# The first dense layer of samples 0 to 511 moved ahead of the last block products, its operands split in the last two quads, context rows stacked in one matmul pass

## The chip, the cores and the metric

The kernel runs on one NeuronCore of a Trainium2 chip. The metric is device time in microseconds (us) of one execution; lower is better. The engines named below are PE (TensorE matmuls; PEld are its weight loads), DVE (VectorE), ACT (ScalarE), POOL (GpSimd) and SP (the queue that issues most transfers).

## What is computed

1024 samples look up 40 rows of 16 numbers (the 40 fields). A three-layer interaction network works on them, and a small dense network follows:

```python
e = jnp.stack([tbl_m[ids[:, m]] for m in range(40)], axis=1)      # (1024, 40, 16)
x = e
for k in (k0, k1, k2):                                            # k0 (128, 40, 40), k1 and k2 (128, 128, 40)
    x = jnp.einsum('bhd,bmd,ohm->bod', x, e, k)
    outputs.append(jnp.sum(x, axis=-1))                           # three times (1024, 128)
z = jnp.concatenate(outputs, axis=1)                              # (1024, 384)
h = jnp.concatenate([z, dense_ctx], axis=1)                       # (1024, 400)
h = jnp.maximum(h @ W_top1 + b_top1, 0.0)                         # 400 -> 512
h = jnp.maximum(h @ W_top2 + b_top2, 0.0)                         # 512 -> 256
y = h @ W_top3                                                    # 256 -> 1
```

Everything is float32. Where the kernel wants a fast matmul in that precision, it splits each operand into a high part (a cast to float32r) and a low part (the rest), and adds three products: high by high, low by high, high by low.

## The kernel before

**Blocks.** The 16 numbers of a sample's field lie side by side, so that a quad of 32 samples has 512 columns, and there are 32 quads. Each quad is four blocks of 128 columns (8 samples), 128 blocks in all. Of a block, the second interaction layer is 10 chunks of 512 columns, three matmuls each (L526 to L528, called layer2). A chunk goes one of two ways. An A chunk goes into one of two banks y_act, ACT scales it into one of eight buffers `scaled` with four instructions (L648), and POOL adds the scaled chunks of a block together (L468). A V chunk goes into one of three banks y_dve, and DVE scales and accumulates it with four instructions (L771), starting from POOL's sum. `slots()` writes the order of A and V chunks by hand: every A chunk is multiplied seven chunks ahead of its block's V chunks. The last two blocks have 6 and 7 A chunks, so that block 127, in place of ten chunks, has only three V chunks left for its own slots.

**Merge, gram, third layer.** DVE merges a block's sums into x2 (L783). Every two blocks PE makes a gram (L543): x2 against the block-diagonal `ebd`, in the banks g_ps and x1_ps; ACT copies both into G (L660). The third layer (L557, 40 float32 matmuls, two records each) runs over a party of blocks: parties are 32, 32, 32, 16 and 16 blocks. All but the last party's third layer are cut up between later chunks; that of the last one (128 samples) follows the last gram and waits for G.

**Dense layers.** They came last. The weights w1, w2 and the context inputs were loaded after the first layer of the last quad but one, into `rotated[0]`, whose rows are free by then. ACT cast each operand to its high part (L705, L712), DVE subtracted to get the low part (L827), and PE worked through `JOBS`: a job is one 128-row output slice of one layer for one half (512 samples). The order was layer one of half 0 (4 jobs), layer two of half 0 (2), layer one of half 1 (4), layer three of half 0 (1), layer two (2) and three (1) of half 1. A job of layer one has 12 matmuls: three products for each of the three z parts and three for the 16 context rows. ACT applies bias and relu (L723), DVE splits the result (L833, L835). Everything ran behind the last third layer.

**Order and waits.** The instructions of each engine are written out in the order of the slots, and each engine does its own in order. What stands behind a waiting instruction on its engine waits too. PE may write the bank of A chunk i+2 only when ACT has read chunk i, and that of V chunk i+3 only when DVE has read chunk i.

Of the kernel before, what the change touches and what calls it, by code (L numbers as in the profile page):

```python
# [119 lines left out]
GB = 2  # L120
# [44 lines left out]
def cin_tower(nc, e_rows, e_half, dense_t, ids, base, table, w1, b1, w2, b2, w3, k0_first, k0_second, k1_t, k2_t, out):  # L165
# [5 lines left out]
    with ExitStack() as ctx:  # L171
# [24 lines left out]
        scaled, scaled_late = shared("scaled", [P, RING, QC])  # L196
# [8 lines left out]
        G = sb("G", [P, M1, PARTY * BB])  # L205
        k1_raw = G[:].rearrange("p m b -> p (m b)")[:, 0:M * P]
# [7 lines left out]
        w1d = late[0:DC, 3 * H1 + F1 * H2:4 * H1 + F1 * H2]  # L214
        dense = late[0:DC, 4 * H1 + F1 * H2:4 * H1 + F1 * H2 + B]
# [5 lines left out]
        def mlp_operands(k1_part):  # L221
            sizes = (3 * H1, F1 * H2, F2, H1, B)
            ends = [sum(sizes[:n + 1]) for n in range(len(sizes))]
            rows = (P, P, P, DC, DC)
            return [k1_part[0:p, end - size:end] for p, size, end in zip(rows, sizes, ends)]

        operands = [w1z_flat, w2_flat, w3s[:], w1d, dense]
        operands_hi, operands_lo = mlp_operands(k1h), mlp_operands(k1l)

        def pieces(buffer):  # L230
            return [buffer[:, first:first + QC] for first in range(0, buffer.shape[1], QC)]

        free = [*pieces(rotated_late[:].rearrange("p g c -> p (g c)")), x1h[0][:], x1h[1][:], x1l[0][:], x1l[1][:],
                *pieces(scaled_late[:].rearrange("p r c -> p (r c)")), *pieces(k2_late[:])]
        z_hi, z_lo = ([free[6 * half + 3 * part:6 * half + 3 * part + 3] for half in range(2)] for part in range(2))
        h_hi, h_lo = ([free[12 + 6 * part:12 + 6 * part + F1], free[12 + 6 * part + F1:12 + 6 * part + F1 + F2]]
                      for part in range(2))
        G_flat = G[:].rearrange("p m b -> p (m b)")
# [14 lines left out]
        mlp_banks = [*y_act, *y_dve, x1_ps, f_ps]  # L253
# [13 lines left out]
        pool_const, ids_ready, sum_step = sem("pool_const"), sem("ids_ready"), sem("sum_step")  # L267

# [7 lines left out]
            sem("scaled_ready"), sem("g_out"), sem("z_out"), sem("mlp_out"), sem("split_high"))  # L276

# [40 lines left out]
        LATE = 7 * 16  # L318
# [25 lines left out]
        def _(sp):  # L344
# [76 lines left out]
        SPLITS_OF_HALF = (len(operands_hi) + 3, len(operands_hi) + 6)  # L421

        @block.gpsimd
        def _(pool):
# [45 lines left out]
            for i, (b, a) in enumerate(A_LIST):  # L470
                for q in range(GATHERS_AT[i - 1] if i else 0, GATHERS_AT[i]):
                    gather(2 + q // EACH, q % EACH)
                if a > 0:
                    add_chunk(i)

        @block.tensor
        def _(pe):
# [70 lines left out]
            def layer3(i, first_field, end_field):  # L548
# [339 lines left out]
```

## Time and profile before

| | |
|---|---|
| median of 3 runs | 1303.62 us (1301.01 to 1304.93) |
| the profiled execution's own time | 1300.99 us |
| its span in the profile | 1299.3 us |
| PE busy | 1259.5 us (97%) |
| DVE, ACT, POOL busy | 1014.6, 869.1, 970.1 us |

The span is the stretch that the profile covers; 1.7 us of the execution's own time lie outside it. Times in rows count from the span's start. A busy PE is not PE at its peak: its matmuls overlap in the records, and the distance from one start to the next is what one costs.

### The profile page before, as it was taken

The page shows a single profiled execution, that of the slowest core. Times are in us where ns is not written, and L with a number is a line of the kernel's source. Part 1 is how long each engine was busy: PE and PEld are TensorE (multiplying, and loading weights), DVE is VectorE, ACT ScalarE, POOL GpSimd, SP SyncE. Part 2 cuts the span into 40 slices and gives each one's busy share as a digit, 9 for nine tenths or more (in the row PEclk, how much of TensorE's full clock was granted, in tenths as well). Part 3 has the DMA queues.
Part 4 walks back from the last instruction along what each step waited for, and adds up shares of the span by engine and source line. Part 5 has one row for each costly group of instructions (what it writes and reads, how often), then busy time and mean ns, then how long its engine had stood idle before and what let it go on. Part 6 is the DMA issues. An engine that isn't in the chain of part 4 may idle for free.

```text
span 1299.3 us, 20745 instructions
## 1 busy us (share of the span) xinstructions
PE 1259.5 (97%) x5498; PEld 939.3 (72%) x5498; DVE 1014.6 (78%) x2940; ACT 869.1 (67%) x2839; POOL 970.1 (75%) x842
## 2 busy tenths in 40 slices
PE   2999999999999999999999999999999999999978
PEld 1676777777787777777787777777777777877766
DVE  4888888888758888888847888888856888678843
ACT  4666777777547777777747777777745777577832
POOL 7878898888758888888847888888856888655700
PEclk9999999999999999999999999999999999999989
DMA  6423632222321222333321333332213332220100
GB/s 177 100 66 85 171 71 47 50 63 66 70 69 32 52 63 67 70 70 70 70 54 18 70 71 70 70 67 66 50 31 69 71 68 55 41 49 3 45 1 1
DMA packets 130175, 81.17 MB, mean 62 GB/s; under 512 B 91192, under 2 KB 98872, under 8 KB 129929
## 3 DMA queue, kind: packets, MB, share of 16 engines
q1 hardware_dynamic: 119666, 77.08, 24.6%
q0 software_dynamic: 10240, 2.64, 2.8%
q8 instruction: 44, 0.72, 0.2%
q14 instruction: 75, 0.61, 0.2%
q10 hardware_dynamic: 150, 0.12, 0.0%
HBM read 73.23 MB, written 3.94 MB: 59 GB/s over the span
## 4 chain that ended last, share of the span: by engine, by line
PE 90%; POOL 3%; DVE 2%; DMA 2%; issue 1%; ACT 1%; SPq 0%; POOLq 0%; ACTq 0%; DVEq 0%
PE x_ps L505 14%; PE y_dve L526 11%; PE y_dve L527 11%; PE y_act L526 11%; PE y_dve L528 10%; PE y_act L527 10%; PE y_act L528 10%; PE g_ps L557 6%; PE g_ps L543 3%; POOL e L428 2%; POOL partial L468 1%; DVE partial L771 1%; DMA rotated<-e_rows 1%; PE x_ps L543 1%; DVE x L783 1%
## 5 line engine op out<-in xcount | busy, mean ns | idle before, releaser
L648 ACT ACTIVATE scaled<-y_act,ec 128x128 f32<-128x128 f32 x2556 | 731.9, 372 | 368.1 <-PE y_act L528 367.1
L771 DVE SCALAR_TENSOR_TENSOR partial<-y_dve,ec,partial 128x128 f32<-128x128 f32 x2544 | 699.2, 339 | 226.2 <-PE y_dve L528 207.4
L468 POOL TENSOR_TENSOR partial<-partial,scaled 128x512 f32<-128x512 f32 x383 | 495.7, 1294 | 99.3 <-ACT scaled L648 72.7
L428 POOL DMA_INDIRECT e<-in_table,ids_all x320 | 306.6, 958 | 56.4 <-issue 23.3
L526 PE MATMUL y_dve<-k1h,x1h 128*128 128x512 f32 x641 | 324.3, 506 | 1.2 <-DVE x1l L744 1.0
L526 PE MATMUL y_act<-k1h,x1h 128*128 128x512 f32 x639 | 282.4, 442 | 1.2 <-issue 1.2
L527 PE MATMUL y_dve<-k1l,x1h 128*128 128x512 f32 x641 | 251.3, 392 | 0.0
L528 PE MATMUL y_dve<-k1h,x1l 128*128 128x512 f32 x641 | 250.2, 390 | 0.0
L527 PE MATMUL y_act<-k1l,x1h 128*128 128x512 f32 x639 | 249.8, 391 | 0.0
L528 PE MATMUL y_act<-k1h,x1l 128*128 128x512 f32 x639 | 249.1, 390 | 0.0
L468 POOL TENSOR_TENSOR partial<-scaled 128x512 f32<-128x512 f32 x128 | 165.7, 1294 | 109.3 <-ACT scaled L648 101.6
L505 PE MATMUL x_ps<-rotated,k0s 120*128 120x512 f32 (+1 forms) x462 | 230.4, 583 | 2.0 <-DVE rotated L739 2.0
L526 PEld LDWEIGHTS y_dve<-k1h,x1h 128*128 128x128 f32 x641 | 120.2, 188 | 70.2 <-DVE partial L771 36.1
L527 PEld LDWEIGHTS y_dve<-k1l,x1h 128*128 128x128 f32 x641 | 120.9, 189 | 51.7 <-issue 36.3
L526 PEld LDWEIGHTS y_act<-k1h,x1h 128*128 128x128 f32 x639 | 120.0, 188 | 42.5 <-issue 16.8
L527 PEld LDWEIGHTS y_act<-k1l,x1h 128*128 128x128 f32 x639 | 120.2, 188 | 37.9 <-issue 15.6
L739 DVE TENSOR_TENSOR rotated<-f_ps,rotated 120x1024 f32<-120x1024 f32 (+2 forms) x132 | 138.1, 1048 | 8.1 <-ACT f_ps L619 5.2
L783 DVE TENSOR_REDUCE x<-partial 128x128 f32<-128x512 f32 (+1 forms) x128 | 140.1, 1094 | 0.0
L528 PEld LDWEIGHTS y_dve<-k1h,x1l 128*128 128x128 f32 x641 | 120.4, 188 | 26.5
L528 PEld LDWEIGHTS y_act<-k1h,x1l 128*128 128x128 f32 x639 | 120.0, 188 | 26.7
L505 PEld LDWEIGHTS x_ps<-rotated,k0s 120*128 120x128 f32 x462 | 88.5, 192 | 22.2 <-DVE rotated L739 1.7
L557 PE MATMUL g_ps<-G,k 128*128 128x256 f32 (+1 forms) x400 | 81.1, 345 | 2.5 <-ACT G L660 1.6
(137 smaller groups left out, 638.0 us busy)
## 6 DMA issues: line engine op xcount, KB each, us to landing
rotated<-e_rows SPq DMA_DIRECT2D x93, 560.0 KB
rotated<-e_rows SPq DMA_DIRECT2D x93, 80.0 KB
e<-in_table,ids_all POOLq DMA_INDIRECT x320, 6.4
ebd<-ec SPq DMA_DIRECT2D x256, 10.0 KB
G<-in_k_t SPq DMA_DIRECT2D x5, 512.0 KB, 5.5
k<-in_k_t SPq DMA_DIRECT2D x1, 2560.0 KB, 16.2
e_rows<-e SPq DMA_DIRECT2D x31, 80.0 KB, 2.4
e_rows<-e SPq DMA_DIRECT2D x31, 40.0 KB, 2.8
```

The source lines that it names most:

```text
L428: pool.indirect_dma_start(e[n % 3][:, g * D:(g + 1) * D], None, table, bass.IndirectOffsetOnAxis(ap=ids_all[:, n, g:g + 1], axis=0))\
L468: nc.gpsimd.tensor_tensor(into, first, scaled[:, i % RING, :], ALU.add).then_inc(sum_step, 1)
L505: nc.tensor.matmul(x1_ps[:, at:at + cols], k0s[:, g, :], rotated[n % 2][0:GP, g, at:at + cols], start=(g == 0), stop=(g == GROUPS - 1)).th ...
L526: nc.tensor.matmul(dst[:], hi, k1h[:, cols], start=True, stop=False)
L527: nc.tensor.matmul(dst[:], hi, k1l[:, cols], start=False, stop=False)
L528: nc.tensor.matmul(dst[:], lo, k1h[:, cols], start=False, stop=True).then_inc(ready, 1)
L543: ins = nc.tensor.matmul(bank[:, i * HB * M1:(i + 1) * HB * M1], x2[b % (2 * GB)][rows, :], ebd[b // JB % 2][rows, b % JB, samples, :].rea ...
L557: ins = nc.tensor.matmul(g_ps[:, 0:samples], k2[:, m * P:(m + 1) * P], G[:, m, 0:samples], start=(m == 0), stop=(m == M - 1))
L648: ins = nc.scalar.activation(scaled[:, i % RING, k * P:(k + 1) * P], y_act[i % YA][:, k * P:(k + 1) * P], ACT.Copy, scale=ec[n % 4][:, j, ...
L739: nc.vector.tensor_tensor(rows, own, rows, ALU.mult).then_inc(pair_ready, 1)
L771: nc.vector.scalar_tensor_tensor(out=into, in0=y_dve[i % YD][:, k * P:(k + 1) * P], scalar=ec[n % 4][:, j, m:m + 1], in1=into if c else su ...
L783: nc.vector.tensor_reduce(x2[b % (2 * GB)][:], terms.rearrange("p k o -> p o k"), AX.X, ALU.add)\
```

## The change

Five things are changed together.

1. **Order of the dense jobs on PE.** Three of the four layer-one jobs of half 0 are written ahead of the last gram, the fourth between that gram and the last third layer. The rest follows the third layer, and layer two of half 1 now stands ahead of layer three of half 0.
2. **Splits inside the blocks.** The six casts (ACT) and six subtractions (DVE) that these jobs need are written into slots of the blocks 121 to 125. The casts and subtractions of the other operands stand between the relus.
3. **Context rows stacked.** The 16 context rows of w1 and of the inputs are loaded three times, at partitions 0, 32 and 64 of a buffer that POOL clears first (one memset of 128x1536). High parts stay at partitions 0 and at one more place, the low part is formed at the third, so that one matmul over 128 rows gives the three products. A layer-one job has 10 matmuls in place of 12; SP issues six small loads in place of two.
4. **Buffers.** The high and low parts, relu results and G are laid out anew: the last two parties use the first half of G, the second half holds splits. Dense jobs cycle over six banks, f_ps first.
5. **Copies of z.** The copy of the second z part out of G is a step of its own (`take_z2`), so that half 1's second z part can be split while the third layer still runs.

```diff
+            if (b, a) == (BLOCKS - JB - 2, 0):
+                pool.wait_ge(l1_step, GROUPS * (len(UNITS) - 1))
+                nc.gpsimd.memset(context, 0.0).then_inc(context_cleared, 1)
...
-            sp.dma_start(w1d, w1[3 * P:3 * P + DC, :]).then_inc(late_in, 16)
             sp.dma_start(w2s, w2.rearrange("(k p) n -> p k n", p=P)).then_inc(late_in, 16)
-            sp.dma_start(dense, dense_t).then_inc(late_in, 16)
+            sp.wait_ge(context_cleared, 1)
+            for rows in CONTEXT_ROWS:
+                sp.dma_start(w1d[rows, :], w1[3 * P:3 * P + DC, :]).then_inc(late_in, 16)
+                sp.dma_start(dense[rows, :], dense_t).then_inc(late_in, 16)
...
+        SPLITS = [*((z[i][:, 0:QC], z_hi[0][i], z_lo[0][i]) for i in range(3)), (w1z_flat, w1z_hi, w1z_lo),
+                  (w1d, w1d_split, None), (dense, dense_split, None), (w2_flat, w2_hi, w2_lo), (w3s[:], w3_hi, w3_lo),
+                  *((z[i][:, QC:2 * QC], z_hi[1][i], z_lo[1][i]) for i in range(3))]
+        SPLITS_AT = {(BLOCKS - 7, 4): 0, (BLOCKS - 7, 7): 1, (BLOCKS - 6, 4): 2, (BLOCKS - 4, 4): 3, (BLOCKS - 4, 8): 4,
+                     (BLOCKS - 3, 4): 5}
...
+                    if (b, u) in SPLITS_AT:
+                        split(SPLITS_AT[b, u])
...
+            def split(n):
+                if n == 3:
+                    act.wait_ge(l1_step, GROUPS * len(UNITS))
+                    act.wait_ge(late_in, LATE)
+                source, hi, lo = SPLITS[n]
+                nc.scalar.copy(hi, source).then_inc(split_high, 1)
...
+            def split(n):
+                source, hi, lo = SPLITS[n]
+                dve.wait_ge(split_high, n + 1)
+                if lo is None:
+                    rows = CONTEXT_ROWS[1 if hi is w1d_split else 2]
+                    source, hi = source[rows, :], hi[rows, :]
+                    lo = hi
+                nc.vector.tensor_tensor(lo, source, hi.bitcast(F32), ALU.subtract).then_inc(split_low, 1)
...
+            for done in range(JOBS_FIRST):
+                dense_layer(done)
+            gram(GRAMS - 1)
+            for done in range(JOBS_FIRST, JOBS_NEXT):
+                dense_layer(done)
+            layer3(len(PARTIES) - 1, 0, M)
+            for done in range(JOBS_NEXT, len(JOBS)):
+                dense_layer(done)
...
+            for done in range(JOBS_FIRST):
+                take_layer(done)
+                split(6 + done)
+            take_gram(GRAMS - 1)
+            take_z2(len(PARTIES) - 1)
+            for done in range(JOBS_FIRST, JOBS_NEXT):
+                take_layer(done)
```

The last piece is ACT's; DVE has the same order of relu splits and operand splits behind its last merge. PE's `dense_layer` is the old loop body with one context matmul at the head of a layer-one job.

On PE, at the end of the blocks, before the change: the last gram (L543, ebd and x2), the third layer (L557, G and k2) and the first matmuls of the first dense job.

```order
L543 MATMUL g_ps<-ebd,x 128x164
L543 MATMUL x_ps<-ebd,x 128x164
L557 MATMUL g_ps<-G,k 128x128 x40
L607 MATMUL y_act<-rotated_late,k1h 128x512
L608 MATMUL y_act<-rotated_late,k1l 128x512
L609 MATMUL y_act<-rotated_late,k1h 128x512
```

The same place after the change: the end of the third dense job, the last gram (now L568), the fourth job (L622 is the context matmul), the third layer (now L582) and the first matmuls of layer two.

```order
L637 MATMUL y_act<-G_late,rotated_late 128x512
L638 MATMUL y_act<-G_late,rotated_late 128x512
L568 MATMUL g_ps<-ebd,x 128x164
L568 MATMUL x_ps<-ebd,x 128x164
L622 MATMUL y_dve<-G_late 128x512
L636 MATMUL y_dve<-G_late,rotated_late 128x512
L637 MATMUL y_dve<-G_late,rotated_late 128x512
L638 MATMUL y_dve<-G_late,rotated_late 128x512
...
L582 MATMUL g_ps<-G,k 128x128 x40
L636 MATMUL y_dve<-k1l,k1h 128x512
```

Forty matmuls of layer one now stand ahead of the third layer, thirty of them ahead of the last gram.

On ACT, in the blocks 122 to 127 before the change (four L648 are one A chunk, the two L660 are a gram's copies):

```order
L648 ACTIVATE scaled<-y_act,ec 128x128 x40
L660 COPY G<-g_ps 128x2x4x41
L660 COPY G<-x_ps 128x2x4x41
L648 ACTIVATE scaled<-y_act,ec 128x128 x28
L660 COPY G<-g_ps 128x2x4x41
```

The same place after the change (L686 are the A chunks, L698 the gram's copies, L723 the casts), from block 124 on:

```order
L686 ACTIVATE scaled<-y_act,ec 128x128 x12
L723 CAST rotated_late<-rotated 128x1536
L686 ACTIVATE scaled<-y_act,ec 128x128 x8
L723 CAST G_late<-rotated 128x512
L686 ACTIVATE scaled<-y_act,ec 128x128 x12
L723 CAST G_late<-rotated 128x1024
L686 ACTIVATE scaled<-y_act,ec 128x128 x8
L698 COPY G<-g_ps 128x2x4x41
L698 COPY G<-x_ps 128x2x4x41
L686 ACTIVATE scaled<-y_act,ec 128x128 x28
```

Three casts stand between the last ten A chunks ahead of a gram; three more of 128x512 stand in the blocks 121 and 122.

On DVE, in the blocks 124 to 127 before the change (four L771 are one V chunk, L783 is a merge):

```order
L771 SCALAR_TENSOR_TENSOR partial<-y_dve,ec,partial 128x128 x20
L783 TENSOR_REDUCE x<-partial 128x128
L771 SCALAR_TENSOR_TENSOR partial<-y_dve,ec,partial 128x128 x16
L783 TENSOR_REDUCE x<-partial 128x128
L771 SCALAR_TENSOR_TENSOR partial<-y_dve,ec,partial 128x128 x8
```

The same place after the change (L833 are the V chunks, L845 the merges, L855 the subtractions):

```order
L833 SCALAR_TENSOR_TENSOR partial<-y_dve,ec,partial 128x128 x8
L855 TENSOR_TENSOR rotated_late<-rotated,rotated_late 128x1536
L833 SCALAR_TENSOR_TENSOR partial<-y_dve,ec,partial 128x128 x8
L855 TENSOR_TENSOR G_late<-rotated,G_late 16x512
L833 SCALAR_TENSOR_TENSOR partial<-y_dve,ec,partial 128x128 x4
L845 TENSOR_REDUCE x<-partial 128x128
L833 SCALAR_TENSOR_TENSOR partial<-y_dve,ec,partial 128x128 x8
L855 TENSOR_TENSOR G_late<-rotated,G_late 16x1024
L833 SCALAR_TENSOR_TENSOR partial<-y_dve,ec,partial 128x128 x12
```

Each subtraction waits for the cast of the same operand, with the V chunks of its block behind it.

## Rows read from the trace of the kernel before

**Rows 1.** The page's chain that ended last: shares of the span by engine.

```profile
PE 90%; POOL 3%; DVE 2%; DMA 2%; issue 1%; ACT 1%; SPq 0%; POOLq 0%; ACTq 0%; DVEq 0%
```

**Rows 2.** Stretches: us, then PE, PEld, DVE, ACT, POOL busy, granted clock, DMA share, GB/s.

```profile
1212.00:1228.00 16.00, 16.00 (x76) 12.95 (x75) 13.86 (x48) 13.85 (x47) 11.68 (x9) 1.00 0.01 2
...
1236.30:1239.00 2.70, 0.07 (x2) 0.00 (x0) 1.33 (x5) 1.27 (x2) 1.17 (x1) 1.00 0.00 0
1239.00:1242.90 3.90, 0.00 (x1) 0.01 (x1) 3.81 (x10) 0.00 (x0) 0.00 (x0) 0.55 0.00 0
1242.90:1249.30 6.40, 5.04 (x25) 4.63 (x26) 2.26 (x2) 4.89 (x7) 0.00 (x0) 0.50 0.00 0
```

**Rows 3.** Timeline, end of POOL's and DVE's block work: start, us, engine, line, [idle before].

```profile
1229.02 1.30 POOL L468 TENSOR_TENSOR partial<-scaled 128x512 f32<-128x512 f32 x1 [2.09 <-ACT scaled L648]
1230.46 7.01 POOL L468 TENSOR_TENSOR partial<-partial,scaled 128x512 f32<-128x512 f32 x5
...
1237.67 1.13 DVE L771 SCALAR_TENSOR_TENSOR partial<-y_dve,ec,partial 128x128 f32<-128x128 f32 x4 [4.48 <-POOL partial L468]
...
1241.82 1.02 DVE L783 TENSOR_REDUCE x<-partial 128x128 f32<-128x512 f32 x1
```

**Rows 4.** Timeline of PE: the last gram and the last third layer.

```profile
1242.90 0.64 PE L543 MATMUL g_ps<-ebd,x 64*128 64x164 f32 x1 [6.52 <-DVE x L783]
...
1245.71 11.07 PE L557 MATMUL g_ps<-G,k 128*128 128x128 f32 x80 [1.35 <-ACT G L660]
```

**Rows 5.** Timeline of PE: starts of dense jobs, and the last ones.

```profile
1256.54 0.48 PE L607 MATMUL y_act<-rotated_late,k1h 128*128 128x512 f32 x1
...
1259.66 0.50 PE L607 MATMUL y_act<-rotated_late,k1h 128*128 128x512 f32 x1
...
1271.99 0.39 PE L607 MATMUL x_ps<-scaled_late,k1h 128*128 128x512 f32 x1
...
1274.71 0.39 PE L607 MATMUL f_ps<-rotated_late,k1h 128*128 128x512 f32 x1
...
1293.80 0.39 PE L609 MATMUL x_ps<-k_late,k1h 128*128 128x512 f32 x1
...
1296.15 0.39 PE L607 MATMUL f_ps<-scaled_late,k1h 128*1 128x512 f32 x1 [1.27 <-DVE k_late L835]
```

**Rows 6.** Timeline of PE: the same third-layer matmuls cut up between chunks, an earlier party.

```profile
1128.49 0.83 PE L557 MATMUL g_ps<-G,k 128*128 128x128 f32 x6
1129.85 0.83 PE L557 MATMUL g_ps<-G,k 128*128 128x128 f32 x6
```

**Rows 7.** Groups by line and shape, whole span: casts and a subtraction; busy us, mean ns.

```profile
L712 ACT CAST rotated_late<-z 128x512 fp32r<-128x512 f32 x5 | 2.8, 616 | 0.0
L705 ACT CAST k1h<-rotated 128x1536 fp32r<-128x1536 f32 x1 | 1.5, 1477 | 0.0
L827 DVE TENSOR_TENSOR k1l<-rotated,k1h 128x1536 fp32r<-128x1536 f32 x1 | 1.8, 1759 | 4.2 <-ACT k1h L705 4.2
```

**Rows 8.** Timeline of ACT, block 124: two neighbouring A chunks.

```profile
1214.58 1.15 ACT L648 ACTIVATE scaled<-y_act,ec 128x128 f32<-128x128 f32 x4 [0.22 <-PE y_act L528]
1215.94 1.15 ACT L648 ACTIVATE scaled<-y_act,ec 128x128 f32<-128x128 f32 x4 [0.21 <-PE y_act L528]
```

**Rows 9.** Transfers: size, median us from issue to landing; then SP's issue of the last load.

```profile
rotated<-in_dense_t SPq DMA_DIRECT2D x1, 64.0 KB, 5.7
b2s<-in_b SPq DMA_DIRECT2D x1, 1.0 KB, 15.1
...
1203.94 0.50 SPq L416 DMA_DIRECT2D rotated<-in_dense_t  x1
```

**Rows 10.** Timeline of POOL: a memset at the start; the first add of block 122.

```profile
0.85 0.20 POOL L433 MEMSET ident<- 128x128 f32 x1
...
1188.69 1.29 POOL L468 TENSOR_TENSOR partial<-scaled 128x512 f32<-128x512 f32 x1 [4.07 <-ACT scaled L648]
```

**Rows 11.** The page's groups: POOL's adds, mean ns of one.

```profile
L468 POOL TENSOR_TENSOR partial<-partial,scaled 128x512 f32<-128x512 f32 x383 | 495.7, 1294 | 99.3 <-ACT scaled L648 72.7
```

More of the change, by code:

```diff
@@ L213, in cin_tower @@
         w2s = late[:, 3 * H1:3 * H1 + F1 * H2].rearrange("p (k n) -> p k n", k=F1)
-        w1d = late[0:DC, 3 * H1 + F1 * H2:4 * H1 + F1 * H2]
-        dense = late[0:DC, 4 * H1 + F1 * H2:4 * H1 + F1 * H2 + B]
+        context = late[:, 3 * H1 + F1 * H2:4 * H1 + F1 * H2 + B]
+        w1d, dense = context[:, 0:H1], context[:, H1:H1 + B]
+        CONTEXT_ROWS = [slice(32 * k, 32 * k + DC) for k in range(3)]
         w1z_flat, w2_flat = late[:, 0:3 * H1], late[:, 3 * H1:3 * H1 + F1 * H2]
@@ L219, in cin_tower @@
         b2s = sb("b2s", [P, F2])
[L221 to L238, printed above, removed]
@@ L239, in cin_tower, with pieces @@
-        relu = [G_flat[:, (F1 + F2 + n) * QC:(F1 + F2 + n + 1) * QC] for n in range(3)]
+        rows_late = rotated_late[:].rearrange("p g c -> p (g c)")
+        G_half = G_late[:, M1 * TB * BB:2 * M1 * TB * BB]
+        def pieces(buffer, first, count):
+            return [buffer[:, k * QC:(k + 1) * QC] for k in range(first, first + count)]
+        w1z_hi, w1z_lo = rows_late[:, 0:3 * H1], rows_late[:, 3 * H1:6 * H1]
+        relu = [*pieces(rotated_odd[:].rearrange("p g c -> p (g c)"), 6, 2),
+                *pieces(G_all[:, M1 * TB * BB:2 * M1 * TB * BB], 9, 1)]
@@ new lines, in cin_tower @@
+        context_split = G_half[:, 6 * QC:9 * QC]
+        w1d_split, dense_split = context_split[:, 0:H1], context_split[:, H1:H1 + B]
+        w2_hi, w2_lo = k1h[:, 0:F1 * H2], k1h[:, 2 * QC:2 * QC + F1 * H2]
+        w3_hi, w3_lo = k1h[:, 4 * QC:4 * QC + F2], k1h[:, 4 * QC + F2:4 * QC + 2 * F2]
+        z_hi = [pieces(G_half, 0, 3), pieces(k1h, 5, 3)]
+        z_lo = [pieces(G_half, 3, 3), [*pieces(k1h, 8, 2), *pieces(k1l, 0, 1)]]
+        h_hi = {(half, 0): pieces(k1l, 1, F1) for half in range(2)}
@@ L240, in cin_tower @@
+        h_lo = {(half, 0): [*pieces(k1l, 1 + F1 + F2, 3), x1h[0][:]] for half in range(2)}
+        h_hi[0, 1], h_lo[0, 1] = pieces(k1l, 1 + F1, F2), [x1l[0][:], x1h[1][:]]
+        h_hi[1, 1], h_lo[1, 1] = pieces(k2_late, 0, F2), pieces(k2_late, F2, F2)
         hidden = (F1, F2, 1)
-        JOBS = [(half, layer, f) for half, layer in ((0, 0), (0, 1), (1, 0), (0, 2), (1, 1), (1, 2))
+        JOBS = [(half, layer, f) for half, layer in ((0, 0), (0, 1), (1, 0), (1, 1), (0, 2), (1, 2))
                 for f in range(hidden[layer])]
@@ L602, in _ @@
                                 wl[:, i * size + f * width:i * size + (f + 1) * width],
-                                h_hi[layer - 1][i], h_lo[layer - 1][i]) for i in range(hidden[layer - 1])]
+                                h_hi[half, layer - 1][i], h_lo[half, layer - 1][i]) for i in range(hidden[layer - 1])]
+                    pe.wait_ge(split_low, SPLIT_W2 if layer == 1 else SPLIT_W3)
                 for i, (wh_i, wl_i, in_hi, in_lo) in enumerate(factors):
+                    if layer == 0 and half == 1:
+                        pe.wait_ge(split_low, SPLIT_Z + i)
                     if layer and f == 0:
                         pe.wait_ge(h_low, PARTS.index((half, layer - 1, i)) + 1)
-                    nc.tensor.matmul(ps, wh_i, in_hi, start=(i == 0), stop=False)
+                    nc.tensor.matmul(ps, wh_i, in_hi, start=(layer > 0 and i == 0), stop=False)
                     nc.tensor.matmul(ps, wl_i, in_hi, start=False, stop=False)
@@ L692, in _ @@
                     if passed == Z_AFTER:
+                        take_z2(party)
                         take_z(party)
@@ L723, in _ @@
                 nc.scalar.activation(relu[part % len(relu)], ps[:], ACT.Relu, bias=bias).then_inc(mlp_out, 1)
+            for done in range(JOBS_FIRST):
[5 more added lines that the diff above has]
+                take_layer(done)
+            act.wait_ge(z2_out, len(PARTIES))
+            split(9)
+            take_z(len(PARTIES) - 1)
+            act.wait_ge(z_out, len(PARTIES))
+            split(10)
+            for done in range(JOBS_NEXT, len(JOBS)):
+                take_layer(done)
         @block.vector
```

104 lines of the change are left out of this document (59 added, 45 removed).

## The prediction

> **What bounds the kernel now.** I read the page's chain first: PE carries 90% of it [rows 1], so through the blocks only PE's own work counts. POOL and DVE, 3% and 2%, can only matter where PE has nothing to do, so I looked for that place in the table of stretches. It is at the end: from 1236.3 to 1242.9 PE is idle, while POOL and then DVE finish block 127, and the granted clock falls to 0.50, the lower of its two levels (1.2 GHz in place of 2.4), and stays there until about 1249.3 [rows 2]. The timeline tells why. Block 127 has six POOL adds in a row, 1.44 us from one to the next, from 1229.02 to 1237.47. DVE waits 4.48 us for the last, works 5.2 us until its last merge at 1242.84 [rows 3], and PE has then been idle for 6.52 us when the last gram starts [rows 4]. Behind it everything is a line again: the gram, ACT's copies, the third layer from 1245.71, the dense jobs from 1256.54 to the end of the span at 1299.3 [rows 4, 5]. So the last 62 us are a drain with a hole in it and a serial tail, and the change moves tail work into the hole.
>
> **The change part by part.**
>
> The dense matmuls behind the third layer. From the first one (1256.54) to the last one of layer two of half 1 (1293.80) it is 37.26 us [rows 5]. A full-clock job of 12 full-height matmuls takes 1274.71 - 1271.99 = 2.72 us, 0.227 us each; the layer-one job with three 16-row matmuls takes 3.12 us, since changing the height costs extra [rows 5]. After the change 24 + 40 + 24 = 88 matmuls stand between the same two points, without the 16-row ones and with layer three of half 0 behind them: 87 x 0.227 = 19.75 us. Gain 17.5 us. The stacked context matmul I take at 0.227, like any 128-row one; the 16-row one in its place can't be cheaper by this trace. Behind that point nothing changes: ACT's relu and DVE's split let the last three matmuls start 2.35 us later [rows 5], and the nine matmuls that are now put in between take 0.23 + 9 x 0.227 = 2.27 us, just inside it. Term 0; if they miss, +0.2.
>
> The hole. The three jobs that now fill it are 30 x 0.227 = 6.8 us against 6.52 us of idle [rows 4]: +0.3. They need operands split by block 125 and three banks; two banks come free when ACT has scaled the last chunk, which is before PE reaches them.
>
> Gram to third layer. Before 1245.71 - 1242.90 = 2.81 us at half clock [rows 2, 4]. The gram itself ended at 1244.36, where the 1.35 us of idle ahead of the third layer begin [rows 4]; half of its 1.46 us and a change of shape make some 0.8 us at full clock by my estimate. Then comes the fourth job, 10 x 0.227 = 2.3 us: 3.1 us. ACT has a relu, a cast (0.62 [rows 7]) and the gram's two copies to do in that time, about 2.6 us, and hides behind PE. +0.3; if ACT is late by a cast, +0.9.
>
> The third layer. PE no longer idles, so I take the clock as full. Cut up between chunks, six of these matmuls come in 1.36 us together with a chunk of 3 x 0.227 = 0.68 us [rows 6]: 0.113 us each. 80 x 0.113 = 9.1 us, against 1256.54 - 1245.71 = 10.83 us [rows 4, 5]: gain 1.75 us. If the clock falls all the same, this gain is zero.
>
> The splits inside the blocks: the one real cost. In the tail, the casts and subtractions ran beside the third layer and cost nothing, so there is no gain to set against them. ACT gets three casts of 0.616, one of 1.477 and, by their sizes, 0.62 and about 1.05 us [rows 7], 5.0 us in all. ACT is busy 1.15 us of each 1.36 us between A chunks, so it has 0.21 us of slack each time [rows 8]. PE starts chunk i+2 two periods less one chunk after it ended chunk i, 2.04 us, and ACT reads in 1.36 us: a lag up to about 0.68 us reaches nobody. The three z casts are 0.616 each with two or three chunks between them: cost 0. The last three, 3.15 us, come within eight A chunks that have slack, ahead of the first chunk that POOL's last six adds wait for: 3.15 - 8 x 0.21 = 1.4 us. That chunk is late by 1.4 us, and since the six adds run at POOL's own pace [rows 3], so is the end. The ends: 0 us if PE's banks and POOL's 2.09 us of idle [rows 3] swallow more than I think, 5.0 us if no slack is usable. I take 1.4, because the slack of each chunk is read directly.
>
> DVE gets six subtractions, the largest 1.76 us [rows 7], together about 5.3 us by size. It has 2.1 us idle in the 16 us before 1228 [rows 2] and waits for ACT's cast with V chunks queued behind. PE stalls only if DVE lags more than some 2 us (three banks: 3 x 1.36 - 0.68 = 3.4 us, less the 1.36 in which it reads a chunk), and at the end there are 4.48 us of waiting to run into [rows 3]. I take 0; without that cover, the excess of the last three, 3.5 us, over 2.1 us, 1.4 us, would land on PE.
>
> Small things, each hidden. POOL's memset is 12 times the 0.20 us one, at most 2.4 us, and POOL idles 4.07 us just behind it [rows 10]; in the open it would cost 2.4 us on POOL, which idles 2.09 us again before its last adds [rows 3]. SP issues eight loads in place of four, 0.5 us each: the last at 1203.94 + 2.0 = 1205.9, landing 5.7 us later at 1211.6 [rows 9]. ACT waits for all of them ahead of the cast behind the chunk that starts at 1214.58 and ends at 1215.73 [rows 8]: 4 us to spare.
>
> **Sum**: -17.5 + 0.3 + 0.3 - 1.75 + 1.4 = -17.2 us, against a span of 1299.3 and an own time of 1300.99 us. That execution was at the fast end of the runs; from the median, 1303.62 - 17.2 = **1286.4 us**.
>
> **The rivals.**
>
> Subtractions and POOL adds get in each other's way. Before, the subtractions that read two SBUF operands stood in the tail, where POOL was done [rows 2]; now they meet POOL's adds, and no row shows such a pair side by side. If one has to wait for the other, each of the six subtractions can wait for an add of 1.29 us [rows 11], 7.8 us at most, 3.9 us on average, and an add as long as 1.76 us for a subtraction [rows 7]. With DVE's slack already spent, 3 to 7.8 us would reach PE through the V banks: 1289.4 to 1294.2, say 1290.3 with the average. Against it: DVE has 4.48 us to run into at the end. The Trainium skill has this as a rule (SBUF — State Buffer, "Who interferes with whom"): a DVE instruction with two SBUF inputs and a GpSimd instruction that reads SBUF exclude each other for a whole instruction, the first to issue wins. It speaks against this change; by it the sum would be the 1290.3 of this rival in place of 1286.4.
>
> The clock falls anyway. If the hole isn't closed (jobs waiting for the last split), the half-clock stretch of about 10 us [rows 2] stays, and the same 10 us at half speed cost about 5 us: 1291.4.
>
> The change doesn't do what it says: DVE's last subtraction is so late that the three jobs start only when the drain is over. Then 6.8 us of matmuls and the clock's 1.75 come back: 1286.4 + 8.6 = 1295. It needs a DVE lag of 10 us, four times what I find.
>
> Slower than before: ACT stands at the large cast for the eleven late loads, with every A chunk, POOL's chain and PE's banks behind it. Each us of landing after 1215.7 is a us on the end, and from 1215.7 + 17.2 = 1232.9 on the kernel is slower. For it: small loads can take long, 15.1 us in the worst row [rows 9]. Against it: that one gives 1221.0, a loss of 5.3 us, 1291.7; 27 us would be needed, for 1286.4 + 21 = 1308.
>
> **How the numbers follow.** Forecast 0.70 (1283 to 1289); POOL against DVE 0.14; clock 0.04; not as said 0.03; loads 0.05, of which 0.03 in the mild form and 0.02 in the slow one. 0.04 is left for what I don't see, half of it without a difference, half slower. The range reaches from the splits at zero cost, 1285.0, less the 2.6 us between the fastest run and the median, to 1293, near the top of the first rival: 1282.4 to 1293. About 0.3% (3.9 us) is what a measurement of this kernel can tell from no change: faster than 1299.7 has 0.94, within 0.02, slower 0.04.
>
> **What would show it.** Right: PE without an idle stretch ahead of the last gram, the granted clock at 1.00 to the end, the third layer in 9.1 us, 20 us from there to the last layer-two matmul, and POOL's last chain starting 1 to 2 us later in the span. Wrong: POOL's adds or DVE's subtractions lengthened or started late beside each other; PE waiting for DVE's sums in the blocks 124 to 126; ACT idle at the large cast until a transfer lands; a clock below 1.00 after 1240.

## The result

The changed kernel takes 1287.4 us (median of 4 runs, 1286.99 to 1288.13) against 1302.68 us (median of 4, 1301.01 to 1304.93) of the kernel before: a ratio of 0.9883, with a 95% interval from 0.987 to 0.9896. It is 15.3 us faster. Its profiled execution took 1287.45 us for a span of 1285.7 us, 13.6 us less than the span before.

First the chain and the hole. These are the page's chain of the changed kernel (shares of the span by engine), and the stretches that answer to [rows 2], with the same columns.

```profile
PE 89%; DVE 3%; POOL 2%; DMA 2%; ACT 2%; issue 1%; SPq 0%; ACTq 0%; DVEq 0%; POOLq 0%
```

```profile
1236.30:1239.00 2.70, 2.70 (x13) 2.03 (x12) 1.86 (x8) 2.46 (x11) 2.44 (x2) 1.00 0.00 0
1239.00:1242.90 3.90, 3.90 (x23) 2.90 (x22) 0.71 (x3) 1.86 (x4) 2.70 (x3) 1.00 0.00 0
1242.90:1249.30 6.40, 6.40 (x33) 4.90 (x32) 6.33 (x15) 3.56 (x7) 0.00 (x0) 1.00 0.00 0
```

PE is busy through all three, and the granted clock (the last column but two) stays at 1.00 where it had fallen to 0.50. The hole is gone. The timeline of PE answers to [rows 4, 5]: the last gram, the third layer, the first matmul of layer two and the last one of half 1.

```profile
1248.03 0.40 PE L568 MATMUL g_ps<-ebd,x 64*128 64x164 f32 x1
...
1251.22 9.09 PE L582 MATMUL g_ps<-G,k 128*128 128x128 f32 x80
1260.07 0.48 PE L636 MATMUL y_dve<-k1l,k1h 128*128 128x512 f32 x1
...
1280.23 0.39 PE L638 MATMUL y_dve<-x1h,k1h 128*128 128x512 f32 x1
```

POOL's first add of block 122 answers to [rows 10], the end of POOL's and DVE's block work to [rows 3].

```profile
1189.39 1.29 POOL L490 TENSOR_TENSOR partial<-scaled 128x512 f32<-128x512 f32 x1 [2.75 <-ACT scaled L686]
...
1232.20 1.29 POOL L490 TENSOR_TENSOR partial<-scaled 128x512 f32<-128x512 f32 x1 [2.43 <-ACT scaled L686]
1234.97 7.02 POOL L490 TENSOR_TENSOR partial<-partial,scaled 128x512 f32<-128x512 f32 x5 [1.48 <-ACT scaled L686]
...
1242.19 1.13 DVE L833 SCALAR_TENSOR_TENSOR partial<-y_dve,ec,partial 128x128 f32<-128x128 f32 x4 [4.03 <-POOL partial L490]
...
1246.40 1.07 DVE L845 TENSOR_REDUCE x<-partial 128x128 f32<-128x512 f32 x1
```

POOL's last adds are no longer in one piece: behind the first it waits 1.48 us for ACT, which didn't happen before, and the last one ends at 1241.99 in place of 1237.47. Put together by stages, from the starts in both traces:

| stage | before | after | difference | the sum's term |
|---|---|---|---|---|
| start to POOL's first add of block 122 | 1188.69 | 1189.39 | +0.70 | none |
| from there to the end of POOL's last add | 48.78 | 52.60 | **+3.82** | +1.4 |
| to the last gram | 5.43 | 6.04 | +0.61 | +0.3 |
| to the third layer | 2.81 | 3.19 | +0.38 | +0.3 |
| to the first dense matmul behind it | 10.83 | 8.85 | -1.98 | -1.75 |
| to the last layer-two matmul of half 1 | 37.26 | 20.16 | -17.10 | -17.5 |
| to the end of the span | 5.50 | 5.47 | -0.03 | 0 |
| sum | 1299.3 | 1285.7 | -13.6 | -17.2 |

The gain is where it was expected, and one stage gives back more than it should: the blocks 122 to 127, into which the casts and subtractions were written. Its length, from POOL's first add of block 122 to the end of its last add, is called T below. It leaves out the start of the program, which differs by some tenths of a us from run to run.

What PE waits for between block 122 and the end (us in total, times, longest us) is new: before, there was no such wait in the blocks.

```profile
PE y_dve L551 <- DVE partial L833: 2.2, 3, 1.1
PE y_act L551 <- ACT scaled L686: 0.2, 1, 0.2
```

The longest of the three is at 1232.06. The chain of waits of the changed kernel, in order of time, says what it came from: DVE's second context subtraction (L855), the last of the six, a 16x1024 one that lasts 2.27 us, in the middle of DVE's V chunks.

```profile
1228.58 2.27 DVE G_late L855
...
1232.06 0.50 PE y_dve L551
```

PE stands there with the A chunks behind it, ACT gets the next A chunk late, and POOL's second add of the last six waits for ACT until 1234.97. The whole of the 3.8 us is on PE: its last gram but one starts 46.86 us behind POOL's first add of block 122 before (at 1235.55) and 50.70 us behind it after (at 1240.09). The 2.4 us of waiting are less than that because a wait is counted from the modelled end of a matmul; from start to start, the four waits and the matmul behind each take 3.5 us more than matmuls 0.23 us apart.

### The profile page after: what moved, and what is told of

The parts are those of the page before. It is cut to its first block, busy times and chain, and to the rows that moved or that the text cites. A ratio compares the mean times of both kernels' runs of the same rounds, so it can differ in the third digit from the quotient of the medians.

```text
span 1285.7 us, 20725 instructions
## 1 busy us (share of the span) xinstructions
PE 1253.3 (97%) x5482; PEld 935.4 (73%) x5482; DVE 1016.8 (79%) x2940; ACT 868.5 (68%) x2839; POOL 972.1 (76%) x843
## 4 chain that ended last, share of the span: by engine, by line
PE 89%; DVE 3%; POOL 2%; DMA 2%; ACT 2%; issue 1%; SPq 0%; ACTq 0%; DVEq 0%; POOLq 0%
PE x_ps L530 14%; PE y_dve L551 11%; PE y_dve L552 11%; PE y_act L551 10%; PE y_dve L553 10%; PE y_act L552 10%; PE y_act L553 10%; PE g_ps L582 5%; PE g_ps L568 3%; POOL e L450 2%; DVE partial L833 1%; ACT scaled L686 1%; DMA rotated<-e_rows 1%; POOL partial L490 1%; PE x_ps L568 1%
## 5 line engine op out<-in xcount | busy, mean ns | idle before, releaser
L686 ACT ACTIVATE scaled<-y_act,ec 128x128 f32<-128x128 f32 x2556 | 731.9, 372 | 368.3 <-PE y_act L553 367.3
L833 DVE SCALAR_TENSOR_TENSOR partial<-y_dve,ec,partial 128x128 f32<-128x128 f32 x2544 | 698.9, 340 | 220.6 <-PE y_dve L553 202.6
L845 DVE TENSOR_REDUCE x<-partial 128x128 f32<-128x512 f32 (+1 forms) x128 | 140.3, 1096 | 0.0
L582 PE MATMUL g_ps<-G,k 128*128 128x256 f32 (+1 forms) x400 | 79.1, 338 | 1.1 <-ACT ec L668 0.9
```

The source lines that it names most:

```text
L686: ins = nc.scalar.activation(scaled[:, i % RING, k * P:(k + 1) * P], y_act[i % YA][:, k * P:(k + 1) * P], ACT.Copy, scale=ec[n % 4][:, j, ...
L833: nc.vector.scalar_tensor_tensor(out=into, in0=y_dve[i % YD][:, k * P:(k + 1) * P], scalar=ec[n % 4][:, j, m:m + 1], in1=into if c else su ...
L845: nc.vector.tensor_reduce(x2[b % (2 * GB)][:], terms.rearrange("p k o -> p o k"), AX.X, ALU.add)\
```

## The experiments

Two things had to be told apart. The first was what makes T 3.8 us longer: DVE's subtractions of two SBUF operands and POOL's adds excluding each other (P in the expectations), or the plain work of the casts and subtractions. The second was what the two halves of the gain rest on: the stacked context rows (H: the change of height costs, beyond the two matmuls saved), and the filled hole (K: the clock falls without it). The timeline rows of the changed kernel that raised the first question, DVE's subtractions and POOL's adds beside them:

```profile
1204.19 1.49 DVE L855 TENSOR_TENSOR G_late<-z,G_late 128x512 fp32r<-128x512 f32 x1
...
1222.68 1.65 DVE L855 TENSOR_TENSOR G_late<-rotated,G_late 16x512 fp32r<-16x512 f32 x1
...
1228.58 2.27 DVE L855 TENSOR_TENSOR G_late<-rotated,G_late 16x1024 fp32r<-16x1024 f32 x1
...
1195.43 1.63 POOL L490 TENSOR_TENSOR partial<-partial,scaled 128x512 f32<-128x512 f32 x1 [0.26 <-ACT scaled L686]
1200.95 4.17 POOL L490 TENSOR_TENSOR partial<-partial,scaled 128x512 f32<-128x512 f32 x3
...
1219.91 1.82 POOL L490 TENSOR_TENSOR partial<-partial,scaled 128x512 f32<-128x512 f32 x1 [0.95 <-ACT scaled L686]
1222.50 1.28 POOL L490 TENSOR_TENSOR partial<-scaled 128x512 f32<-128x512 f32 x1 [0.77 <-ACT scaled L686]
1223.93 5.84 POOL L490 TENSOR_TENSOR partial<-partial,scaled 128x512 f32<-128x512 f32 x4
...
1248.45 1.22 DVE L855 TENSOR_TENSOR k1h<-rotated,k1h 128x1024 fp32r<-128x1024 f32 x1
...
1251.79 0.68 DVE L855 TENSOR_TENSOR k1h<-z,k1h 128x512 fp32r<-128x512 f32 x1
```

The same operation, also with both operands in SBUF, takes 0.68 us for 128x512 and 1.22 us for 128x1024 in the tail of the same trace, where POOL is done (the last two rows). Beside POOL's adds it takes 1.49, 1.65 and 2.27 us, and these records end 0.56, 0.55 and 1.08 us behind the end of a POOL add (1205.12, 1223.78, 1229.77), a little less than the subtraction alone needs. The other way round, two POOL adds of 1.29 us [rows 11] last 1.63 and 1.82 us, each begun while a subtraction ran (from 1195.24 and from 1218.82).

### The changed kernel again

> The changed kernel once more, on the chip of the runs beside it. Both theories: 1287.4 us within 1 us, and 52.6 us from POOL's first add of block 122 to its last add (48.8 us in the kernel before).

Measured: 1286.63 us (1286.53 to 1286.85, 4 runs), ratio 0.9887 [0.9872, 0.9903] against 1301.19 us of before on the same chip. These are POOL's first add of block 122 and its last five.

```profile
1188.82 1.29 POOL L490 TENSOR_TENSOR partial<-scaled 128x512 f32<-128x512 f32 x1 [2.76 <-ACT scaled L686]
...
1234.35 7.02 POOL L490 TENSOR_TENSOR partial<-partial,scaled 128x512 f32<-128x512 f32 x5 [1.54 <-ACT scaled L686]
```

T is 1241.37 - 1188.82 = 52.55 us, against 52.60 in the first profile. So T repeats to a few hundredths, and the next runs can be read against it.

### The subtractions read PSUM in place of SBUF

```diff
+                if n < SPLIT_CONTEXT:
+                    count, cols = hi.shape[0], hi.shape[1]
+                    rows = slice(0, count) if lo is not hi else rows
+                    psum = f_ps[rows, :].rearrange("p (a c) -> p a c", a=1).to_broadcast([count, cols // QC, QC])
+                    nc.vector.tensor_tensor(lo.rearrange("p (a c) -> p a c", c=QC), psum,
+                                            hi.bitcast(F32).rearrange("p (a c) -> p a c", c=QC), ALU.subtract)\
+                        .then_inc(split_low, 1)
+                    return
...
+            nc.vector.memset(f_ps[:], 0.0)
```

> The six subtractions inside the blocks read their first operand from a PSUM bank (zeros or old rows, so the low parts are not the right ones) and so have one SBUF input; same sizes, same places. Theory P (a subtraction with two SBUF inputs and a POOL add exclude each other, and the wait reaches PE through the V banks): no subtraction longer than 1.8 us and none stretched, PE's waits for DVE in the blocks 123 to 126 go from 2.2 us to under 0.5 us, 50.2 us from POOL's first add of block 122 to its last, 1285.0 us. Theory C (the casts on ACT are the price, DVE's waits run into its idle time at the end): 52.6 us and 1287.4 us as before.

Measured: 1284.53 us (1283.19 to 1285.49, 4 runs), ratio 0.9872 [0.9857, 0.9887]. The timeline of DVE (L859 is the subtraction from PSUM), and POOL's first add of block 122 and its last five:

```profile
1203.36 0.69 DVE L859 TENSOR_TENSOR G_late<-f_ps,G_late 128x512 fp32r<-128x512 f32 x1
1217.21 1.76 DVE L859 TENSOR_TENSOR rotated_late<-f_ps,rotated_late 128x1536 fp32r<-128x1536 f32 x1 [0.40 <-ACT rotated_late L723]
1221.07 0.69 DVE L859 TENSOR_TENSOR G_late<-f_ps,G_late 16x512 fp32r<-16x512 f32 x1
1226.03 1.22 DVE L859 TENSOR_TENSOR G_late<-f_ps,G_late 16x1024 fp32r<-16x1024 f32 x1
...
1188.58 1.29 POOL L490 TENSOR_TENSOR partial<-scaled 128x512 f32<-128x512 f32 x1 [2.75 <-ACT scaled L686]
...
1231.38 7.03 POOL L490 TENSOR_TENSOR partial<-partial,scaled 128x512 f32<-128x512 f32 x5 [0.40 <-ACT scaled L686]
```

With the same sizes at the same places, no subtraction is longer than its size, POOL's adds are back at 1.28 to 1.30 us, and PE waits no more for DVE. T is 1238.41 - 1188.58 = 49.83 us. That is near the 50.2 us of theory P and away from the 52.6 of theory C. The exclusion is worth 52.55 - 49.83 = 2.7 us of T. It is shown: but for one memset of the bank at the program's start, nothing was changed on DVE except where one operand lies.

### The subtractions one column wide

```diff
...
+                if n < SPLIT_CONTEXT:
+                    source, hi, lo = source[:, 0:1], hi[:, 0:1], lo[:, 0:1]
                 nc.vector.tensor_tensor(lo, source, hi.bitcast(F32), ALU.subtract).then_inc(split_low, 1)
```

> The six subtractions inside the blocks are one column wide, so DVE's added work is gone while its waits for the casts stay; the layer-one jobs of half 0 read the high parts where they read low ones, the same number of matmuls, and half 1 does so for the weights. Theory P: what the casts alone cost is left, 1.4 us by the prediction's slack: 50.2 us from POOL's first add of block 122 to its last, 1285.0 us, the same as with one SBUF input; if DVE's plain work of 5.3 us matters too, up to 1 us less than that kernel. Theory C: 52.6 us, 1287.4 us.

Measured: 1283.39 us (1282.91 to 1283.66, 4 runs), ratio 0.9862 [0.9846, 0.9877]. Two of DVE's rows (L857), PE's one wait in the blocks, and POOL's first add of block 122 and its last five:

```profile
1219.90 0.15 DVE L857 TENSOR_TENSOR G_late<-rotated,G_late 16x1 fp32r<-16x1 f32 x1 [0.35 <-ACT G_late L723]
...
1224.30 0.88 DVE L857 TENSOR_TENSOR G_late<-rotated,G_late 16x1 fp32r<-16x1 f32 x1
...
1218.38 0.50 PE L551 MATMUL y_act<-k1h,x1h 128*128 128x512 f32 x1 [0.25 <-ACT scaled L686]
...
1188.88 1.29 POOL L490 TENSOR_TENSOR partial<-scaled 128x512 f32<-128x512 f32 x1 [2.75 <-ACT scaled L686]
...
1231.20 7.04 POOL L490 TENSOR_TENSOR partial<-partial,scaled 128x512 f32<-128x512 f32 x5
```

T is 1238.24 - 1188.88 = 49.36 us. With the casts in full and the subtractions almost gone, 0.58 us is left over the 48.78 of before. So the 3.8 us are 0.6 us of casts on ACT, 0.5 us of the subtractions' own time on DVE (49.83 - 49.36) and 2.7 us of exclusion. The row of PE shows where the casts cost it: the matmul at 1218.38 comes 0.63 us behind the one before it and 0.34 us ahead of the next, in place of 0.23 each, 0.5 us in all, and it waits for ACT's read of an A chunk behind the large cast. One subtraction of 16 numbers still lasts 0.88 us, beside POOL's adds: it waits for an add like a large one.

### Only the z splits earlier

```diff
-        SPLITS_AT = {(BLOCKS - 7, 4): 0, (BLOCKS - 7, 7): 1, (BLOCKS - 6, 4): 2, (BLOCKS - 4, 4): 3, (BLOCKS - 4, 8): 4,
+        SPLITS_AT = {(BLOCKS - 16, 4): 0, (BLOCKS - 12, 4): 1, (BLOCKS - 8, 4): 2, (BLOCKS - 4, 4): 3, (BLOCKS - 4, 8): 4,
```

> Only the three z splits are moved, to the blocks 112, 116 and 120, beside the first layer; the three others stay in the blocks 124 and 125. Theory P: the stretched z subtraction and its 0.44 us of PE waiting go, the two stretched context subtractions and their 0.6 and 1.1 us stay: 51.4 us from POOL's first add of block 122 to its last, 1285.5 us. Theory C (the casts): ACT's lag of the blocks 121 and 122 is gone, 52.4 us, 1286.5 us.

Measured: 1285.75 us (1284.79 to 1290.66, 4 runs), ratio 0.9868 [0.9852, 0.9885]. The profiled execution is the 1290.66 one. In it PE stood 2.98 us at 55 us of the span, where DVE waited 3.09 us for a load, and the granted clock was 0.83 from 50 to 60 us, so the span can't be compared, but T can.

```profile
1193.61 1.29 POOL L490 TENSOR_TENSOR partial<-scaled 128x512 f32<-128x512 f32 x1 [2.76 <-ACT scaled L686]
...
1238.18 7.02 POOL L490 TENSOR_TENSOR partial<-partial,scaled 128x512 f32<-128x512 f32 x5 [1.48 <-ACT scaled L686]
```

T is 1245.20 - 1193.61 = 51.59 us, 1.0 us less than the changed kernel's and near theory P's 51.4; the z subtractions last 0.67 to 0.70 us, the two context subtractions still 1.64 and 2.28 us. Of the 3.8 us, the z splits carry 1.0, and the splits of w1 and the context rows in the blocks 124 and 125 carry the rest.

### All splits spread out and earlier

```diff
-                  *((z[i][:, 0:QC], z_hi[0][i], z_lo[0][i]) for i in range(3)), (w1z_flat, w1z_hi, w1z_lo),
-                  (w1d, w1d_split, None), (dense, dense_split, None), (w2_flat, w2_hi, w2_lo), (w3s[:], w3_hi, w3_lo),
+                  *((z[i][:, 0:QC], z_hi[0][i], z_lo[0][i]) for i in range(3)),
+                  (w1d, w1d_split, None), (dense, dense_split, None),
+                  *((w1z_flat[:, i * H1:(i + 1) * H1], w1z_hi[:, i * H1:(i + 1) * H1], w1z_lo[:, i * H1:(i + 1) * H1])
+                    for i in range(3)), (w2_flat, w2_hi, w2_lo), (w3s[:], w3_hi, w3_lo),
...
+        SPLITS_AT = {(BLOCKS - 24, 4): 0, (BLOCKS - 16, 4): 1, (BLOCKS - 12, 4): 2, (BLOCKS - 8, 4): 3, (BLOCKS - 8, 8): 4,
+                     (BLOCKS - 6, 4): 5, (BLOCKS - 5, 8): 6, (BLOCKS - 3, 8): 7}
```

w1 is split in three pieces of 512 columns, the context rows in block 120. For that, the late loads go ahead of the last `place_diagonal` on SP, and POOL's memset ahead of the adds of block 120.

> The same work spread: z splits in the blocks 104, 112 and 116, the late loads ahead of the last diagonal and the context splits in block 120 beside the first layer, w1 in three pieces in the blocks 122, 123 and 125. Both theories: 0 to 1 us of the 3.8 us left, 49 to 50 us from POOL's first add of block 122 to its last, 1283.6 to 1284.8 us. If it is not faster than the changed kernel, the cost is not where the splits stand.

Measured: 1282.9 us (1282.6 to 1288.07, 5 runs), ratio 0.9874 [0.9858, 0.989], on the chip where the changed kernel took 1286.63. POOL's first add of block 122 and its last five, and on PE the last gram (L572) and the third layer (L586):

```profile
1188.62 1.29 POOL L493 TENSOR_TENSOR partial<-scaled 128x512 f32<-128x512 f32 x1 [4.05 <-ACT scaled L690]
...
1230.45 7.03 POOL L493 TENSOR_TENSOR partial<-partial,scaled 128x512 f32<-128x512 f32 x5
...
1243.44 0.40 PE L572 MATMUL g_ps<-ebd,x 64*128 64x164 f32 x1
...
1246.63 9.09 PE L586 MATMUL g_ps<-G,k 128*128 128x128 f32 x80
```

T is 1237.48 - 1188.62 = 48.86 us: 0.08 us above the kernel before and just under the 49 to 50 us expected, with all six splits still done. T leaves out the pieces that now stand ahead of block 122, but they don't show either: the block starts at 1188.62, against 1188.82 in the second profile of the changed kernel. Two of the pieces still met an add (1.15 and 0.82 us in place of 0.69, at 1201.98 and 1226.88), and DVE had room for it there: behind block 122 PE waits for nobody. By the medians this version is 3.7 us faster than the changed kernel, which is also what T gives (52.55 - 48.86 = 3.7). Its five runs reach from 1282.6 to 1288.07 us, and the two ratios' intervals overlap; the proof of the gain is T, not the ratio.

### The context rows in three matmuls

```diff
-                    nc.tensor.matmul(ps, w1d_split[:, f * P:(f + 1) * P], dense_split[:, half * QC:(half + 1) * QC],
-                                     start=True, stop=False)
+                    for k, rows in enumerate(CONTEXT_ROWS[0:1] * 3):
+                        nc.tensor.matmul(ps, w1d_split[rows, f * P:(f + 1) * P],
+                                         dense_split[rows, half * QC:(half + 1) * QC], start=(k == 0), stop=False)
```

> The stacking alone undone: each layer-one job multiplies the context in three matmuls of 16 rows in place of one of 128 (all three read the high parts, so the result differs). Theory H (a change of height costs as well as the matmul): a job goes from 2.33 to 3.1 us, all eight jobs are on the path because PE reaches the last gram after DVE, so 8 x 0.8 = 6.4 us: 1293.0 us. Theory N (only the two extra matmuls count): 8 x 2 x 0.23 = 3.7 us, 1290.3 us.

Measured: 1293.5 us (1293.36 to 1297.51, 4 runs), ratio 0.994 [0.9919, 0.9962]; theory H said 1293.0, theory N 1290.3. The timeline of PE, the first two jobs:

```profile
1240.26 0.96 PE L623 MATMUL f_ps<-G_late 16*128 16x512 f32 x3
1241.15 0.50 PE L637 MATMUL f_ps<-G_late,rotated_late 128*128 128x512 f32 x1
1241.49 0.39 PE L638 MATMUL f_ps<-G_late,rotated_late 128*128 128x512 f32 x1
...
1243.11 0.39 PE L639 MATMUL f_ps<-G_late,rotated_late 128*128 128x512 f32 x1
1243.43 0.96 PE L623 MATMUL y_act<-G_late 16*128 16x512 f32 x3
```

The jobs start 3.17 and 3.19 us apart, against 2.33 to 2.42 in the changed kernel. Two more matmuls are 0.46 us of it. The rest, 0.4 us, lies at the changes of height: 0.32 us in place of 0.23 from the last full-height start to the first 16-row one, 0.89 in place of 0.69 for the three of them, 0.34 in place of 0.23 behind the first full-height one. Eight jobs of layer one at 0.86 us are 6.9 us, which is what the kernel lost against 1286.63 (the two were measured on different chips; their spans differ by 6.5 us). The clock stayed at 1.00. So the stacking is worth 6.5 to 6.9 us of the gain, nearly half of it in the height, not in the number of matmuls. The Trainium skill (TensorEngine Tiling (Array Packing), "Key Properties") says that changing the tiling mode drains TensorE. Whether 16 rows beside 128 are such a change no run here shows; what these rows show is the cost, some 0.4 us for the way there and back.

### The jobs behind the last gram

```diff
-            for done in range(JOBS_FIRST):
-                dense_layer(done)
             gram(GRAMS - 1)
-            for done in range(JOBS_FIRST, JOBS_NEXT):
+            for done in range(JOBS_NEXT):
                 dense_layer(done)
             layer3(len(PARTIES) - 1, 0, M)
```

> The filling of the hole alone undone: the same four jobs stand behind the last gram, ahead of the third layer. Theory K (the granted clock falls in the hole): PE idles 6.5 us, the clock falls to 0.50 and comes back only after 5 to 7 us of work; 6.6 us of matmuls out of the hole plus some 3 us of half clock, 1296.2 us. Theory W (only the work counts): 6.6 us, 1293.2 us, the clock 1.00 in the jobs.

Measured: 1295.45 us (1295.01 to 1296.01, 4 runs), ratio 0.9944 [0.9927, 0.9961]; theory K said 1296.2, theory W 1293.2. The stretches around the gram, in the columns of [rows 2], and the timeline of PE from the gram on, with the third layer of the changed kernel's second profile as the last row:

```profile
1243.00:1246.70 3.70, 0.00 (x0) 0.00 (x0) 3.67 (x10) 0.00 (x0) 0.00 (x0) 0.80 0.00 0
1246.70:1250.00 3.30, 3.24 (x12) 2.54 (x13) 0.01 (x1) 0.00 (x0) 0.00 (x0) 0.50 0.00 0
1250.00:1252.40 2.40, 2.40 (x8) 1.88 (x7) 0.00 (x0) 0.00 (x0) 0.00 (x0) 0.57 0.00 0
1252.40:1260.00 7.60, 7.39 (x33) 5.68 (x32) 5.17 (x9) 5.14 (x10) 0.00 (x0) 1.00 0.00 0
```

```profile
1246.76 0.64 PE L568 MATMUL g_ps<-ebd,x 64*128 64x164 f32 x1 [6.49 <-DVE x L843]
...
1248.15 0.79 PE L622 MATMUL f_ps<-G_late 128*128 128x512 f32 x1
...
1252.36 0.39 PE L622 MATMUL y_act<-G_late 128*128 128x512 f32 x1
...
1259.72 2.50 PE L582 MATMUL g_ps<-G,k 128*128 128x128 f32 x20 [0.21 <-ACT G L696]
...
1250.61 9.09 PE L582 MATMUL g_ps<-G,k 128*128 128x128 f32 x80
```

The hole is back (6.49 us, as in [rows 4]), and so is the lower clock. The first job takes 4.21 us, the second 2.32. The third layer starts 9.1 us later than in the second profile of the changed kernel (1250.61; block 122 starts at the same time in both, 1188.8), although the gram is 0.66 us earlier (there 1247.42). Three more jobs of 2.33 us stand between the two, the first job is 1.9 us longer at half clock, the gram 0.6 us, and ACT's copies come 0.2 us late: 7.0 + 1.9 + 0.6 + 0.2 - 0.66 = 9.0. So filling the hole gives 8.8 us (against 1286.63, measured on another chip), about 2.5 of them through the clock.

## Why the prediction was right, and where it was not

The forecast was 1286.4 us, and 1287.4 came out, inside the range. The change itself was forecast at -17.2 us and measured at -15.3 by the medians, -13.6 in the two profiled spans; the median of before moved from 1303.62 to 1302.68 with one more run. So the sum was 3.6 us too good, 2.4 us of it in one term, and that the time came out within 1.0 us is in part luck: taken off the profiled execution, 1300.99, in place of the median, the same sum gives 1283.8.

**What was read rightly.** The hole, the tail and the clock. The dense matmuls gave 17.1 us against 17.5; the 87 matmuls took 0.232 us each in place of 0.227. The third layer took 8.85 us from its start to the next matmul, 9.09 us in its record, against 9.1. The clock was at 1.00 to the end. ACT's work between the gram and the third layer stayed hidden, and 3.19 us against 3.1 were needed there. Behind the last layer-two matmul nothing changed, and the late loads held up nobody: ACT's large cast starts at 1217.29, right behind the A chunk ahead of it. POOL's memset took 1.38 us, below its bound of 2.4, and lay in the idle time that was named for it: 2.75 us of waiting are still left behind it. Of the signs that were listed, four came as written; the fifth, POOL's last chain 1 to 2 us later, was 3.2 us (1232.20 against 1229.02). Of the signs of being wrong two came as well: lengthened subtractions and adds beside each other, and PE waiting for DVE's sums.

**The hole's small term.** +0.61 against +0.3. PE, not DVE, is last there: DVE's last merge ends at 1247.47, and PE reaches the gram at 1248.03. The three jobs take 7.1 us where 6.8 were worked out: the first matmul after a gram costs 0.33, and the others come 0.233 us apart, not 0.227.

**The splits inside the blocks: the step that failed.** The sum had 1.4 us for ACT's casts and 0 for DVE's subtractions; the stage cost 3.8. The casts alone cost 0.6 (the run with one-column subtractions, an upper bound, since one of them waited 0.7 us for POOL), and not in the way the sum had it, as three casts that make POOL's last chain late: 3.15 - 8 x 0.21 (which is 1.47, not 1.4). PE loses 0.5 us in one place, behind the large cast (1218.38 in that run). This wait of 0.2 us for ACT is in all runs that make the large cast in one piece, and not in the version that cuts it in three. The prediction's own bound, a lag of ACT of 0.68 us that reaches nobody, was not held against that cast; held against it, it gives 1.48 - 0.21 - 0.68 = 0.59 us. DVE's own work (5.7 us by the rows from PSUM, not the 5.3 of the prediction) costs 0.5, and the exclusion 2.7. The step that gave DVE 0 rested on two covers. The one at the end, 4.48 us, is still there (4.03), but it doesn't help: PE in the blocks 123 to 126 wants its V banks long before. The other, a lag of up to 2 us before PE stalls, was nearly enough for subtractions of their plain length: from PSUM, they made PE wait nowhere in its records and cost 0.5 us. With some 2.8 us more in three of them, it wasn't, and PE stood 2.2 us.

**The rival was the mechanism.** "Subtractions and POOL adds get in each other's way" was put aside at 0.14, with 3 to 7.8 us as its price and 3.9 as its mean. It happened, and three of six subtractions and two adds were stretched. It cost 2.7 us: not each subtraction met an add, and where POOL lost (0.34 and 0.53 us), it had idle time behind it. So the forecast's case and this rival were no alternatives but terms of one sum. With this term alone put right, the time would have been 1286.4 + 2.7 - 0.8 (the casts) + 0.5 (DVE's plain work) = 1288.8; with the 1.2 us by which the other stages missed, and less the 2.6 us by which the median lay above the profiled execution, it is the 1287.4 measured. What argued against it, the 4.48 us at the end, was cover at the wrong place.

The Trainium skill's rule (SBUF — State Buffer, "Who interferes with whom") says that a DVE instruction with two SBUF inputs and a GpSimd instruction that reads SBUF exclude each other for a whole instruction, and that one with a single SBUF input (outside DVE's two-port modes) doesn't. The rows agree with both halves: 2.27 us against 1.22 for the same subtraction with its first operand in SBUF or in PSUM.

The other rivals did not come: the clock did not fall, the three jobs ran in the hole, and no transfer was late. The run with the jobs behind the gram shows that the clock rival was real, and overpriced: the lower clock cost 2.5 us, not 5. The 10 us that the prediction took at half clock [rows 2] had 3.9 us of idle PE in them, from 1239.0 to 1242.9; in this run PE worked some 5 us at it, from 1246.76 to about 1252. The rival of the late loads has a slip: loads 27 us from issue to landing give 1286.4 + 17.2 = 1303.6 us by its own rule, not 1308. No run bears on it.

**What stays open.** Of the 0.7 us ahead of block 122 in the first profile, 0.45 are there by 61 us of the span (the same first-layer matmul starts at 60.82 before and 61.27 after), among waits for the first loads; in the second profile the whole was 0.1. The two runs that undo the stacking and the filling give 15.3 to 15.7 us of the 19.1 us that the two gaining stages of the table hold. The fourth job, between the gram and the third layer, and layer three of half 0, moved behind layer two of half 1, were not undone by themselves.

## What to carry to other kernels

A hole ahead of the last dependent step is worth more than its length when serial work behind it can fill it: here 6.5 us of idle gave 8.8, with the clock staying up. Before an operand split is moved from a quiet tail into busy blocks, look at what stands beside it: a VectorE subtraction with both operands in SBUF next to GpSimd adds lasts up to 1 us longer than its size says, and idle time later on DVE doesn't pay for it when PE waits for its banks now. Cut such work into pieces as large as the slack, and place them blocks earlier, one at a time, or give it an operand in PSUM; that last way ran here only with old rows of a bank in the operand's place.

## What the runs showed of the hardware

- A subtraction on 16 partitions waits for a POOL add like one on 128: 1.65 us for 16x512 against 0.69 from PSUM. Even a 16x1 one lasted 0.88 us in place of 0.15.
- The wait does not show as idle time: the instruction's record is longer. It hits either engine, 1.63 and 1.82 us for POOL adds of 1.29.
- Three 16-row matmuls among full-height ones cost 0.4 us a job beyond their number.
- After 6.49 us of idle, PE worked from 1246.76 to about 1252 at half clock (matmuls 0.43 us apart), then at the full one (0.23).
